# One maximum instruction for the three unmasked score blocks of a head pair, in a decoder layer on Trainium2

**Profile.** How to read it: one execution, slowest core, us unless ns; L and a number is a source line. 1 busy time by engine, 2 the same in 40 slices (tenths; PEclk the granted TensorE clock), 3 DMA queues, 4 the chain that set the end, 5 groups by cost and what they waited for, 6 DMA issues and landing times.

```text
span 406.6 us, 5800 instructions
## 1 busy us (share of the span) xinstructions
PE 338.4 (83%) x2037; PEld 265.0 (65%) x2037; DVE 234.2 (58%) x458; ACT 204.4 (50%) x328; POOL 282.3 (69%) x225
## 2 busy tenths in 40 slices
PE   0369658799988847467799898998999999999995
PEld 0247446456665635455588677886888888888883
DVE  4786687766577576655555474544543544444433
ACT  2226422389876978521665444735454454445331
POOL 3363276968878979493488786749896877986830
PEclk9999998999996969559699999999999999999999
DMA  7400000026000000000852674364664665466101
GB/s 230 155 1 0 2 0 1 6 65 172 2 6 2 6 0 2 0 2 22 235 168 67 174 195 133 95 162 115 191 172 130 177 193 166 122 164 202 61 0 52
DMA packets 53053, 37.05 MB, mean 91 GB/s; under 512 B 36025, under 2 KB 46689, under 8 KB 53025
## 3 DMA queue, kind: packets, MB, share of 16 engines
q1 hardware_dynamic: 52528, 35.93, 31.8%
q10 hardware_dynamic: 496, 0.76, 0.6%
HBM read 35.36 MB, written 1.18 MB: 90 GB/s over the span
## 4 chain that ended last, share of the span: by engine, by line
PE 65%; DVE 13%; ACT 8%; POOL 6%; issue 3%; DMA 2%; SPq 1%; POOLq 0%; DVEq 0%; ACTq 0%
PE ps L444 50%; POOL ptl L656 2%; PE ps L938 2%; DMA wraw<-in_L_attn_Wo 2%; PE ps L886 2%; ACT pt L766 2%; DVE pl L1200 2%; PE ps L942 2%; PE ps L1100 2%; DVE hl L543 2%; PE ps L959 2%; DVE mx L1331 2%; PE ps L887 2%; PE ps L962 1%; DVE stats L1133 1%
## 5 line engine op out<-in xcount | busy, mean ns | idle before, releaser
L343 POOL TENSOR_TENSOR gl<-wstage,gh 128x768 fp32r<-128x768 f32 x48 | 88.7, 1851 | 20.5 <-ACT gh L428 20.5
L356 POOL TENSOR_TENSOR tg<-sg,wb 128x512 f32<-128x512 f32 x48 | 70.1, 1461 | 26.9 <-ACT sg L414 25.1
L543 DVE TENSOR_TENSOR hl<-hf,hh 128x512 fp32r<-128x512 f32 x48 | 53.3, 1111 | 42.4 <-ACT hh L418 42.4
L444 PE MATMUL ps<-zth,gh 128*128 128x512 f32 x192 | 77.1, 402 | 0.7 <-ACT sg L414 0.7
L444 PE MATMUL ps<-ztl,gh 128*128 128x512 f32 x192 | 75.9, 395 | 0.0
L444 PE MATMUL ps<-zth,gl 128*128 128x512 f32 x192 | 75.9, 395 | 0.0
L539 DVE TENSOR_TENSOR hf<-ps,tg 128x512 f32<-128x512 f32 x48 | 33.1, 691 | 56.9 <-POOL tg L356 56.8
L418 ACT ACTIVATE hh<-hf 128x512 fp32r<-128x512 f32 x48 | 30.2, 630 | 70.3 <-DVE hf L539 70.3
L656 POOL TENSOR_TENSOR ptl<-pt,pth 128x768 f16<-128x768 f32 x32 | 52.8, 1653 | 11.1 <-ACT pth L772 10.8
L428 ACT ACTIVATE gh<-wstage 128x768 fp32r<-128x768 f32 x48 | 39.9, 839 | 21.3 <-PE ps L444 11.8
L444 PEld LDWEIGHTS ps<-zth,gh 128*128 128x128 f32 x192 | 37.0, 193 | 8.9 <-ACT sg L414 1.1
(11 more groups left out here) (154 smaller groups left out, 636.3 us busy)
## 6 DMA issues: line engine op xcount, KB each, us to landing
wstage<-in_L_ffn_w_gate SPq DMA_DIRECT2D x32, 192.0 KB, 3.8
wstage<-in_L_ffn_w_up SPq DMA_DIRECT2D x32, 192.0 KB, 4.3
wstage<-in_L_ffn_w_down SPq DMA_DIRECT2D x16, 384.0 KB, 5.0
wb<-routing_t SPq DMA_DIRECT2D x32, 192.0 KB, 3.0
wb<-routing_t SPq DMA_DIRECT2D x32, 128.0 KB, 2.9
wb<-routing_t SPq DMA_DIRECT2D x32, 64.0 KB, 2.7
xs<-in_x SPq DMA_DIRECT2D x4, 256.0 KB, 7.8
cw<-in_ctx SPq DMA_DIRECT2D x1, 1024.0 KB, 9.9
```

The lines of the kernel that those rows point to most:

```text
L343: pool.tensor_tensor(gl[:, r % 2, part], wstage[:, r % 2, part], gh[:, r % 2, part].bitcast(F32), ALU.subtract).then_inc(g["glo"], 1)
L356: pool.tensor_tensor(tg[:, q % 2], sg[:, q % 2], wb[:, r % 2, c], ALU.mult).then_inc(g["tmul"], 1)
L444: mm = pe.matmul(dst, a, b, start=first and k == 0 and j == 0, stop=last and k == n - 1 and j == 2, skip_group_check=True)
L543: dve.tensor_tensor(hl[:, q % 3], hf[:, q % 2], hh[:, q % 3].bitcast(F32), ALU.subtract).then_inc(g["hlo"], 1)
```

**Old kernel.**

| what | us |
|---|---|
| median of 3 runs | 410.65 |
| lowest and highest | 408.85, 411.18 |
| the profiled execution's own time | 408.42 |
| its span in the trace | 406.6 |
| TensorE busy | 338.4 (83%) |
| VectorE busy | 234.2 (58%) |
| ScalarE busy | 204.4 (50%) |
| GpSimd busy | 282.3 (69%) |
| first and last start of a maximum over scores | 46.7 to 130.0 |

**Task.**

```python
Q = split_heads(Xn @ Wq + bq)
K = split_heads(Xn @ Wk + bk)
V = split_heads(Xn @ Wv + bv)
scores = jnp.einsum('bhqd,bhkd->bhqk', Q, K) / jnp.sqrt(jnp.float32(D_HEAD))
causal = jnp.tril(jnp.ones((n_ctx, n_ctx), dtype=bool))
scores = jnp.where(causal, scores, jnp.float32(-jnp.inf))
A = jax.nn.softmax(scores, axis=-1)
AV = jnp.einsum('bhqk,bhkd->bhqd', A, V)
```

**Modification.** The two query tiles of a score tile are written in the other order: the second query tile comes first, so the four blocks of a bank are (query tile 1, keys 0), (1, keys 1), (0, keys 0), (0, keys 1), and the wholly masked one is last. The two blocks with a diagonal now lie side by side, and the mask is added with one contiguous output. One reduce takes the maxima of the first three blocks of both heads into three slots of `mx`. Once a batch, after its last pair, one more VectorE instruction takes the maximum of slots 0 and 1, which is that of query tile 1; the transposes wait for it through a semaphore of its own.

```diff
-    mx = sb("mx", [P, NB, 2, NH], F32)
+    mx = sb("mx", [P, NB, 3, NH], F32)
...
-                pe.wait_ge(g["s_max"], 2 * NB * NPAIR)
+                pe.wait_ge(g["s_max"], NB * NPAIR)
...
                 if n:
-                    pe.wait_ge(g["s_max"], 2 * n)
+                    pe.wait_ge(g["s_max"], n)
                 for a in range(2):
                     rs = slice(ROWS * a, ROWS * (a + 1))
-                    for qt in range(2):
+                    for qt in (1, 0):
                         c0 = b * S + qt * P
-                        pe.matmul(SB[:, a, qt * S:(qt + 1) * S], qst[rs, hp, c0:c0 + P], kst[rs, hp, bs(b)],
-                                  start=(qt == 0), stop=False, skip_group_check=True)
+                        pe.matmul(SB[:, a, (1 - qt) * S:(2 - qt) * S], qst[rs, hp, c0:c0 + P], kst[rs, hp, bs(b)],
+                                  start=(qt == 1), stop=False, skip_group_check=True)
                 for a in range(2):
-                    blocks = SB[:, a, :].rearrange("p (n c) -> p n c", c=P)[:, 0:4:3, :]
-                    mm = pe.matmul(blocks, ident_bf[:, :], mask_s[:, :, :], start=False, stop=True,
-                                   skip_group_check=True)
+                    mm = pe.matmul(SB[:, a, P:3 * P], ident_bf[:, :], mask_s[:, :, :].rearrange("p n c -> p (n c)"),
+                                   start=False, stop=True, skip_group_check=True)
...
-                    pe.wait_ge(g["s_max"], 2 * NPAIR * (b + 1))
+                    pe.wait_ge(g["mxs"], b + 1)
                     for qt in range(2):
-                        mm = pe.transpose(ps[0:NH, M1, qt * P:(qt + 1) * P], mx[:, b, qt], ident)
+                        mm = pe.transpose(ps[0:NH, M1, qt * P:(qt + 1) * P], mx[:, b, 2 * (1 - qt)], ident)
...
                     dve.wait_ge(g["s_ready"], n + 1)
-                    dve.tensor_reduce(mx[:, b, 0, 2 * hp:2 * hp + 2], SB[:, :, 0:P], AX.X, ALU.max
+                    dve.tensor_reduce(mx[:, b, :, 2 * hp:2 * hp + 2].rearrange("p n a -> p a n"),
+                                      SB[:, :, 0:3 * P].rearrange("p a (n c) -> p a n c", c=P), AX.X, ALU.max
                                       ).then_inc(g["s_max"], 1)
-                    dve.tensor_reduce(mx[:, b, 1, 2 * hp:2 * hp + 2], SB[:, :, S:2 * S], AX.X, ALU.max
-                                      ).then_inc(g["s_max"], 1)
+                    if hp == NPAIR - 1:
+                        dve.wait_ge(g["s_max"], n + 1)
+                        dve.tensor_tensor(mx[:, b, 0], mx[:, b, 0], mx[:, b, 1], ALU.max).then_inc(g["mxs"], 1)
```

More of the change, by code:

```diff
@@ L228, in decoder_layer @@
         names = ("ah al ambs amxs atp av_ready avt_n bias_x cab car cen cev cs1 cs2 cs3 cs4 csb csc csf ctr ctp down e_ready "
-                 "exs fin ftp gate ghi glo hhi hlo hmul lg lmxs mng mnl mtp osums pff ph16 phh pj pl16 pll qam qev "
+                 "exs fin ftp gate ghi glo hhi hlo hmul lg lmxs mng mnl mtp mxs osums pff ph16 phh pj pl16 pll qam qev "
                  "qs1 qs2 qs3 qs4 qsb qsc qsf qtp reps rev rev2 rin rp rtp rwt s_max s_ready silu t_ready tmul "
```

**After the run.** Slower: a run takes 0.62% more time than it did.

| kernel | median us | range | runs |
|---|---|---|---|
| before | 410.05 | 408.12 to 411.18 | 14 |
| after | 412.43 | 410.81 to 414.84 | 14 |

The changed kernel is slower: ratio 1.0062, with a 95% interval of 1.0040 to 1.0085, so about 2.4 us. Its profiled execution took 411.66 us, with a span of 409.8 us; the profiled execution of the kernel before took 408.42 us, with a span of 406.6, so these two lie 3.2 us apart, more than the medians do.

A forecast was written before the change was run, and what follows sets the result against it. With one score tile, TensorE's matmuls and VectorE's reduces alternate between 47 and 130 us. Of 5.4 us VectorE time spared, 1.7 us on the path plus 0.5 us, partly eaten, gave net 1.6 us: 409.1 us, range 406.9 to 411.2.

The forecast's parts named there:

- The maximum once a batch: Between 47 and 130 us, a maximum over 16 columns, estimated 0.18 us, four times, hidden behind the next pair's scores.
- The saving: One VectorE instruction fewer per head pair, about 0.17 us each, 5.4 us of VectorE time over 32 pairs; net 1.6 us.
- ten times on the path: From 58 to 125 us the chain of waits passes the second reduce about ten times: 10 x 0.17 = 1.7 us.
- other work of VectorE that starts earlier: Up to 71 us, VectorE work queued behind the maxima starts earlier, which may add 0.5 us of gain.
- eaten again: After 71 us GpSimd, busy 17.51 of 20 us, has a backlog of probabilities; later pairs' gains are partly lost, unsized.
- The estimate of the duration itself: One merged reduce of 768 elements per pair takes an estimated 0.94 us in place of 1.10.
- The way to end slower: Four-level read with scattered output costs 0.3 us more per pair on ten passages, combines exposed: 412.6 us; slower by over 0.5% 0.12.

**Why the prediction was wrong.**

**The main cause.** The forecast was 409.1 us, 1.6 us faster than before. The kernel became about 2.4 us slower instead (410.05 to 412.43 us), because of the four VectorE instructions that take the maximum of two slots once a batch. Each reads two operands in SBUF, and in all eight executions that were profiled, four in the changed kernel and four in the kernel before with them added, it ended 0.03 to 0.04 us after a GpSimd instruction. Two of the four in the changed kernel took 1.62 and 1.35 us on 16 columns, ended 0.03 us after GpSimd's 128x768 subtraction of 1.64 us, and TensorE waited for them, 0.83 and 1.01 us. With the four left out, the changed kernel took 410.23 us, as the kernel before did in the 35 runs beside the experiments (410.13). With them in place but written as reduces with one SBUF operand it took 410.32. Added to the kernel before, they alone brought it to 412.08. Leaving them out takes the cost away, adding them brings it back, and the reduce in the same place shows that it hangs on the form of the instruction.

**The maximum once a batch: wrong, and this decides.** The prediction priced it at 0.18 us, four times, hidden, because TensorE asks for it only behind the next pair's scores. The order was right: around 92 us the reduce ended at 92.26, and TensorE was free for the transposes 0.7 us later with its weight load (94.03 less 1.08 of idle) and 0.97 us later with its matmul (94.06 less 0.83). A maximum of 0.19 us fits in, as the run with the one-operand form showed. The step that failed is the price: it came from durations of reduces that read PSUM, which have one source, and was applied to an instruction with two sources in SBUF, in a stretch where GpSimd was busy 17.16 of 21 us before the change, the last of the five busy times:

```profile
89.00:110.00 21.00, 19.91 (x257) 13.75 (x255) 12.92 (x27) 18.51 (x26) 17.16 (x15) 1.00 0.44 113
```

The Trainium skill, "SBUF — State Buffer", section "Who interferes with whom", says that a VectorE instruction with two SBUF inputs contends with a GpSimd instruction that reads SBUF, since its second input comes through a shared read interface, and that one with at most one SBUF input, outside the modes with two ports, does not; the same section counts `tensor_reduce` among those that never contend on this chip. By that rule the price was up to GpSimd's 1.65 us and not 0.18, and the traces agree on both sides: 0.18 to 1.69 us with two operands, 0.19 us four times out of four with one.

**The saving: mis-sized.** The prediction took 0.17 us for each instruction spared, the part of a duration that doesn't grow with the elements, and counted it ten times on the path: 1.7 us, and 0.5 us more for other work of VectorE that starts earlier, of which a part would be eaten again: 1.6 us net. But durations of neighbouring instructions overlap. Before, the second reduce started 0.34 us after the first, whose duration was 0.42 us; the pair spanned 1.02 us, from 66.77 to 67.79:

```profile
66.77 0.42 DVE L1329 TENSOR_REDUCE mx<-ps 128x2 f32<-128x256 f32 x1 [0.33 <-PE ps L942]
67.11 0.68 DVE L1331 TENSOR_REDUCE mx<-ps 128x2 f32<-128x512 f32 x1
```

The merged one took 0.96. So 0.06 us a pair was to be had, about 0.6 us over ten passages. Of that, and of the 0.5 us for earlier work, the whole time shows nothing: two reduces with the new tile order took 409.77 us and one took 410.23, each with an interval of about 0.2% to either side. The estimate of the duration itself, 0.94 us, was close to the measured 0.958.

The Trainium skill, "VectorE: DVE Perf Modes", section "The DRAIN you can't avoid", says that the next VectorE instruction does not start until the pipeline has emptied, and adds that one which is not held starts earlier. The trace shows the second case: the next reduce started 0.08 us before the end of the one ahead.

**The way to end slower: the time was near, the reason was not.** The prediction named 412.6 us if the four-level read with scattered output were slow and the maxima of the slots exposed; 412.43 was measured. The read was not slow: 958 ns for 768 elements lies on the line through 424 ns for 256 and 680 for 512 within 22 ns. The exposure was real, but at 0.18 us each the four maxima could make only 0.7 us of it; they cost about three times that. That the named time came near is luck. All ways to end slower together were given 0.12.

**What stays open.** Of the 2.4 us, TensorE's two waits show 1.84 in the trace of the changed kernel; where the four maxima were added to the kernel before, its two waits were 1.0 us of about 2. A point on the chain, GpSimd's `rstd` near the end of the attention's row work, stood at 166.23 and 166.78 us in these two, and at 164.10, 164.52, 164.63 and 164.29 in the kernel before, with the four left out, with the one-operand form, and with the new tile order alone. So most of the loss lies ahead of that point, and some tenths move between kernels with no cause that the runs isolate. How the rest comes about isn't shown. TensorE's granted clock may have a part in it: it was 0.939 as the mean over the runs of the changed kernel and 0.942 with the maxima added, against 0.945 to 0.948 in the other four kernels. Three runs of the changed kernel at 0.945 took 410.81 to 411.38 us, five at 0.936 took 412.13 to 414.15. Since the lower clock goes with the four instructions, it is a way in which they cost time or a consequence of the waits, and the runs don't tell which.

**What to carry to other kernels.**

Merging two neighbouring instructions of one engine saves what the pair spans, from the start of the first to the end of the last, less the span of the merged one, and not the difference of their durations. What a merge needs in addition, however small, has to be priced by its operands and by what runs beside it: a VectorE instruction with two SBUF operands can cost as much as the instruction that GpSimd is in, here 1.6 us for 16 columns. Where an engine further on waits for it, write it as a reduce over the two slots if the operation allows, which took 0.19 us here.

One SBUF operand is not enough by itself. In the kernel before, a `tensor_scalar` with one, on 512 columns, varied as widely:

```profile
L504 DVE TENSOR_SCALAR xq<-xq x4: 426/971/1698, 127.5 to 208.4; 128x512 uint32<-128x512 uint32 x4
```

The longest of these four began at 127.46 us, 0.23 us after a GpSimd instruction of 1.65 us. No run here isolates what it waited for, so look at each kind of instruction in the trace.

**What the runs showed of the hardware.**

- A two-operand VectorE instruction on 128x16 fp32 in SBUF took 0.18 to 1.69 us. All eight profiled executions ended 0.03 to 0.04 us after a GpSimd instruction; the shortest, 0.18 and 0.20 us, began 0.15 and 0.17 us before that end. What it takes with GpSimd idle, no run shows.
- A reduce of 32 elements a partition, from SBUF, took 0.19 us in all four executions, two of them begun 0.05 and 0.32 us behind the start of a GpSimd instruction of 1.65 us.
- The wait did not go the other way for this small instruction: GpSimd's 128x768 instruction took 1.65 us when VectorE's had started 0.01 us before it (111.31 and 111.32 us in the run that added it to the kernel before), the same as when it came behind.
- Two reduces from PSUM, one behind the other and with no wait between them, overlap by 0.08 us; their durations may not be added (0.42 and 0.68 us span 1.02).
